# Layer 0's V products in two column groups per head pair, a reordered opening, and extra products of ones

## What was changed

For the three batches before the last one, `pair` replaces the four like-built blocks of steps: the V products of blocks 2 and 3 of the previous pair and its `z0` stand together after the first block of scores, and those of blocks 0 and 1 of this pair stand together ahead of the last block of scores. The maxima stand singly between the scores. In the opening, x is transferred first, only the modulation weights of the first norm are transferred and multiplied ahead of the first projection, the weights arrive in three transfers, the last step of the first layer norm is on VectorE, `gates` and `xp` of batch 0 come after the first scores, the maxima alternate with the products of V, and products of ones (not used by anything) are issued at four places. The last batch of layer 0 keeps its order, and layer 1 keeps its own.

```diff
@@ constants
-WARM = 11
+WARM, WARM_VE, WARM_RSTD, WARM_HT = 16, 6, 4, 4
@@ path_steps: a head pair of every batch but the last
+    def pair(k, p):
+
+        maxima, turned = ahead(k, p)
+        prev = (k, p - 1) if p else (k - 1, PAIRS - 1)
...
+        add(k, "sc0", p, 0)
+        beside("sc0")
+        if k == p == 0:
+            add(0, "gates")
+            add(0, "xp")
...
+        if prev[0] >= 0:
+            add(prev[0], "pv0", prev[1], 2)
+            add(prev[0], "pv0", prev[1], 3)
+            add(prev[0], "z0", prev[1])
...
+        steps.append(maxima[0])
+        add(k, "sc0", p, 1)
+        add(k, "sum0", p, 1)
+        steps.append(maxima[1])
+        beside("max1")
+        add(k, "sc0", p, 2)
+        add(k, "sum0", p, 2)
+        steps.append(maxima[2])
+        if p == 0 and k:
+            add(k, "v0", 0)
+        steps.append(maxima[3])
+        beside("max3")
+        if prev[0] >= 0:
+            add(prev[0], "zt", prev[1])
+        if p == 0 and k:
+            add(k, "v0", 1)
+        add(k, "pv0", p, 0)
+        add(k, "pv0", p, 1)
+        beside("pv")
+        add(k, "sc0", p, 3)
+        add(k, "sum0", p, 3)
+        steps.append(turned)
+        if prev[0] >= 0:
+            add(prev[0], "rzb", prev[1])
+            add(prev[0], "rz0", prev[1])
+        project(k, p)
+        beside("end")
@@ path_steps: the opening
-    for s in (("load",), ("init", 0), ("ln", 0), ("lnb", 0), ("init", 1), ("ht", 0), ("scb",),
-              ("proj0", 0), ("v0", 0), ("v0", 1), ("gates",), ("xp",)):
+    for s in (("load",), ("init", 0), ("ln", 0), ("init", 1), ("lnb", 0), ("init", 5), ("ht", 0), ("scb",),
+              ("init", 7), ("proj0", 0), ("v0", 0), ("max0", 0, 0), ("init", 6), ("max0", 0, 1), ("v0", 1),
+              ("max0", 0, 2), ("max0", 0, 3), ("proj0", 1), ("init", 2)):
         add(0, *s)
-    for i in range(4):
-        add(0, "max0", 0, i)
-    add(0, "proj0", 1)
-    add(0, "init", 2)
     add(0, "mt0", 0)
     for k in range(total):
         for p in range(PAIRS):
+            if k < last:
+                pair(k, p)
+                continue
@@ SyncE
-            sp.dma_start(craw, cT).then_inc(s_c, 16)
             sp.dma_start(xin[:, :, :], xv[0]).then_inc(x_in.sem, 16)
-            for l in range(2):
-                sp.dma_start(rawm.rearrange("p (l k) d -> p l k d", l=2)[:, :, 2 * l:2 * l + 2, :],
-                             wmod[:, :, 3 * l:3 * l + 2, :]).then_inc(s_mod, 16)
-            sp.dma_start(raw0, wqkv0).then_inc(s_wq, 16)
+            sp.dma_start(craw, cT).then_inc(s_c, 16)
+            sp.dma_start(rawm[:, 0:2, :], wmod[:, 0, 0:2, :]).then_inc(s_mod0, 16)
+            for q, landed in zip(w0_parts, s_wq):
+                sp.dma_start(raw0[:, q], wqkv0[:, q]).then_inc(landed, 16)
+            sp.dma_start(rawm[:, 4:6, :], wmod[:, 1, 0:2, :]).then_inc(s_mod, 16)
+            sp.dma_start(rawm.rearrange("p (l k) d -> p l k d", l=2)[:, :, 2:4, :],
+                         wmod[:, :, 3:5, :]).then_inc(s_mod, 16)
@@ ScalarE, init
+                for part in {1: (0, 1), 5: (2,)}.get(n, ()):
+                    act.wait_ge(s_wq[part], 16)
+                    q = w0_parts[part]
+                    act.activation(w0[:, 0, q], raw0[:, q], COPY).then_inc(s_whi, 1)
+                if n == 6:
+
+                    act.wait_ge(s_pm, 2)
+                    mp = O[:, 0:6 * B].rearrange("p (k b) -> p k b", k=6)
+                    act.activation(modc[:, 2::2, :], mp[:, 0::2, :], COPY).then_inc(s_modc, 1)
+                    act.activation(modc[:, 3::2, :], mp[:, 1::2, :], ID, bias=1.0).then_inc(s_modc, 1)
@@ VectorE
+            def lnb(ph, n):
+
+                if ph.k or n:
+                    return
+                dve.wait_ge(rstd_up[0].sem, rstd_up[0].at(ph.path, 0))
+                for c in range(NC):
+                    i = dve.tensor_scalar(nrm[:, c, :], xin[:, c, :], rstd[:, c:c + 1], shift[:, c:c + 1],
+                                          ALU.mult, ALU.add)
+                i.then_inc(nrm_up[0].sem, 1)
@@ TensorE
-            for _ in range(WARM):
-                mm(O[:, 0:P], ones[:, :], ones[:, :])
+            def busy(n):
+
+                for _ in range(n):
+                    mm(O[:, 0:P], ones[:, :], ones[:, :])
+
+            busy(WARM)
 
 
             pe.wait_ge(s_silu, 2)
-            pe.wait_ge(s_mod, 32)
-            mp = side[:, 0, 0:8 * B].rearrange("p (k b) -> p k b", k=8)
-            for k in range(8):
-                i = mm(mp[:, k, :], rawm[:, k, :], sT[:, k // 4, :])
+            pe.wait_ge(s_mod0, 16)
+            mp = side[:, 0, 0:2 * B].rearrange("p (k b) -> p k b", k=2)
+            for k in range(2):
+                i = mm(mp[:, k, :], rawm[:, k, :], sT[:, 0, :])
             i.then_inc(s_pm, 1)
+            pe.wait_ge(ve_up[0].sem, 1)
+            busy(WARM_VE)
+            pe.wait_ge(rstd_up[0].sem, 1)
+            busy(WARM_RSTD)
             pe.wait_ge(s_modc, 2)
...
+            def init(ph, n):
+
+                if n == 7:
+                    busy(WARM_HT)
+                if n == 6:
+                    pe.wait_ge(s_mod, 32)
+                    for k in range(6):
+                        i = mm(O[:, k * B:k * B + B], rawm[:, 2 + k, :], sT[:, (2 + k) // 4, :])
+                    i.then_inc(s_pm, 1)
```

More of the change, by code:

```diff
@@ L60, in ahead, with beside @@
         return [(first, ("max1", 0, i)) for i in range(8)], (first, ("mt1", 0))
+    def pair(k, p):
+        maxima, turned = ahead(k, p)
+        prev = (k, p - 1) if p else (k - 1, PAIRS - 1)
+        def beside(spot):
+            if k:
+                for s in {(1, "sc0"): [("out0",), ("ln", 1)], (1, "max1"): [("lnb", 1)], (2, "sc0"): [("ht", 1)],
+                          (2, "max3"): [("count",)],
+                          (3, "sc0"): [("full",)] if k == EARLY else []}.get((p, spot), ()):
+                    add(k - 1, *s)
+            for s in {(0, "sc0"): [("load",)], (1, "end"): [("ln", 0)], (2, "sc0"): [("scb",)],
+                      (2, "max1"): [("lnb", 0)], (2, "pv"): [("ht", 0)], (3, "max3"): [("gates",)],
+                      (3, "end"): [("xp",)]}.get((p, spot), ()):
+                add(k + 1, *s)
+        add(k, "sc0", p, 0)
[3 more added lines that the diff above has]
+            add(0, "xp")
+        if k == 0 and p in (1, 2):
+            add(0, "init", 2 + p)
+        if prev[0] >= 0:
+            add(prev[0], "pv0", prev[1], 2)
+            add(prev[0], "pv0", prev[1], 3)
+            add(prev[0], "z0", prev[1])
+        if 0 < PAIRS * k + p <= E1:
+            add(k, "expert", PAIRS * k + p - 1)
+        steps.append(maxima[0])
[25 more added lines that the diff above has]
+        beside("end")
     def project(k, p):
@@ L67, in after0 @@
     def after0(k, at):
[L69 to L78, removed]
+        between = {(1, 0): [("out0",), ("ln", 1)], (1, 1): [("lnb", 1)], (1, 2): [("ht", 1)], (1, 3): [("gate0",)],
+                   (2, 0): [("pos",)]}
         for s in between.get(at, ()):
@@ L109, in path_steps @@
                     add(k, "sum0", p, jc)
-                elif prev[0] >= 0:
+                else:
+                    if p == 0:
+                        add(prev[0], "pv0", prev[1], NC - 2)
                     add(prev[0], "pv0", prev[1], NC - 1)
-                if p == jc == 0 and k:
+                if p == jc == 0:
                     add(k, "v0", 0)
@@ L116, in path_steps @@
                     add(k, "pv0", p, jc - 1)
-                if k == 0 and (p, jc) in ((1, 0), (2, 0)):
-                    add(0, "init", 2 + p)
-                if jc == 1 and prev[0] >= 0:
+                if jc == 1:
                     add(prev[0], "z0", prev[1])
-                if jc == 1 and 0 < PAIRS * k + p <= E1:
-                    add(k, "expert", PAIRS * k + p - 1)
                 if jc in (1, 2):
@@ L127, in path_steps @@
                     steps.append(turned)
-                    if prev[0] >= 0:
-                        add(prev[0], "zt", prev[1])
+                    add(prev[0], "zt", prev[1])
+                    add(prev[0], "rzb", prev[1])
                     project(k, p)
[L131 to L138, removed]
+                after0(k - 1, (p, jc))
+                before1(first, (p, jc))
+            add(prev[0], "rz0", prev[1])
     groups = [(k, g) for k in range(first, total) for g in range(G)]
@@ L163, in path_steps @@
                         add(last, ("zt", "rz0")[jc - 2], PAIRS - 1)
+                    if n == 0 and jc == 2:
+                        add(last, "rzb", PAIRS - 1)
                     if n == 1:
@@ L414, in build_program @@
         Y = side[:, 0, :].rearrange("p (c d) -> p c d", c=NC)
-        s_wq = sem("loaded_w0")
+        s_wq = [sem(f"loaded_w0_{q}") for q in "qkv"]
         s_small = sem("loaded_small")
@@ L421, in build_program @@
         s_bo = sem("loaded_output_bias")
+        s_mod0 = sem("loaded_mod_columns0")
         s_mod = sem("loaded_mod")
@@ L487, in build_program @@
```

(39 more changed lines are left out.)

## The program it belongs to

```python
mod = (_silu(L0_c) @ L0_wmod).reshape(L0_c.shape[0], 6, 1, -1)
sa, ca, ga, sb, cb, gb = (mod[:, 0], ..., mod[:, 5])
h = _layernorm(x, axis=-1) * (1 + ca) + sa
# attention: 8 heads of 64
q, k, v = (h @ Wq, h @ Wk, h @ Wv), split into heads
sim = jnp.einsum('bhid,bhjd->bhij', q, k) * 64 ** -0.5
attn = jax.nn.softmax(sim, axis=-1)
out = jnp.einsum('bhij,bhjd->bhid', attn, v)
x = x + ga * (out.reshape(b, n, 512) @ Wout + bout)
```

## The kernel as it stood

| | before |
|---|---|
| time, median of 3 runs | 592.99 us (590.55 to 593.39) |
| time of the profiled execution | 592.99 us |
| its span on the slowest core (core 3) | 591.2 us |
| TensorE matmul busy | 555.2 us (94%) |
| VectorE busy | 377.1 us (64%) |
| ScalarE busy | 337.3 us (57%) |
| GpSimd busy | 268.8 us (45%) |
| granted TensorE clock, mean of core 3 | 0.974 |
| 0 to 20 us: TensorE busy, granted clock | 13.70 us, 0.74 |
| 20 to 65 us: TensorE busy, granted clock | 42.00 us, 0.92 |
| 65 to 140 us: TensorE busy, granted clock | 74.27 us, 1.00 |
| 65 to 140 us: VectorE, ScalarE, GpSimd busy | 53.69, 45.26, 43.11 us |

### Its profile

The page is one execution under the profiler, slowest core; times in us unless marked ns, Lnnn a source line. Parts: engine busy times, 40 slices in busy tenths (PEclk is TensorE's granted clock), DMA queues, the critical chain, the costliest instruction groups (busy, mean ns, idle before and its releaser), DMA issues.

```text
span 591.2 us, 8732 instructions; the slowest of 8 cores (584.6 to 591.2 us)
## 1 busy us (share of the span) xinstructions
PE 555.2 (94%) x3164; PEld 349.5 (59%) x3164; DVE 377.1 (64%) x684; ACT 337.3 (57%) x508; POOL 268.8 (45%) x223
## 2 busy tenths in 40 slices
PE   6799999999999999899989999999999997999997
PEld 5554546545554456444455445447667775888886
DVE  3547756786578746858676765894743357666556
ACT  3445764675467555455556456767466655556563
POOL 3145644565455644465222012405334445566664
PEclk7789999999999999989999799999999998999999
DMA  7205760000000000000000000000000000000000
GB/s 175 77 1 132 228 177 1 1 0 19 1 1 1 1 1 0 2 0 2 1 1 1 2 0 1 2 0 1 1 1 1 2 1 0 1 19 1 1 1 23
DMA packets 11168, 13.03 MB, mean 22 GB/s; under 512 B 1360, under 2 KB 8944, under 8 KB 11120
## 3 DMA queue, kind: packets, MB, share of 16 engines
q1 hardware_dynamic: 11120, 12.41, 7.6%
HBM read 11.86 MB, written 0.55 MB: 21 GB/s over the span
## 4 chain that ended last, share of the span: by engine, by line
PE 63%; DVE 18%; issue 8%; ACT 6%; POOL 2%; DMA 1%; SPq 0%; POOLq 0%; DVEq 0%; ACTq 0%
PE ring L1377 37%; PE O L1377 13%; PE Y L1377 9%; DVE nm L1213 3%; DVE nm L1086 3%; ACT nrm L850 2%; PE Y L1473 2%; DVE st L1058 1%; POOL rstd L742 1%; DMA Pt<-wmod 1%; DVE th L1288 1%; ACT th L979 1%; DVE acc L1347 1%; PE ring L1647 1%; POOL hs L810 1%
## 5 line engine op out<-in xcount | busy, mean ns | idle before, releaser
L810 POOL TENSOR_TENSOR hs<-hs,th 128x512 f32<-128x512 f32 x63 | 93.1, 1480 | 98.4 <-DVE th L1288 98.3
L1377 PE MATMUL O<-Pt,V 128*64 128x512 f32 (+1 forms) x512 | 104.4, 620 | 0.0
L878 ACT ACTIVATE Pt<-ring 128x1024 f32<-128x1024 f32 x64 | 65.4, 1022 | 59.6 <-PE ring L1377 58.2
L1377 PE MATMUL ring<-hT,w 128*128 128x512 f32 (+1 forms) x336 | 93.6, 415 | 2.3 <-ACT hT L843 1.0
L1288 DVE SCALAR_TENSOR_TENSOR th<-th,ring 128x512 f32<-128x512 f32 x64 | 44.0, 687 | 77.5 <-ACT th L979 77.1
L1086 DVE TENSOR_REDUCE nm<-ring 128x2 f32<-128x1024 f32 x64 | 75.2, 1220 | 26.9 <-PE ring L1377 26.7
L941 ACT ACTIVATE Pt<-ring 128x1024 f32<-128x1024 f32 x64 | 65.1, 1024 | 42.2 <-PE ring L1377 42.0
L1213 DVE TENSOR_REDUCE nm<-ring 128x2 f32<-128x1024 f32 x64 | 76.1, 1220 | 19.6 <-PE ring L1377 19.3
L1377 PE MATMUL ring<-qk 64*128 64x512 f32 x512 | 83.6, 436 | 4.4 <-DVE nm L1086 2.1
L756 POOL TENSOR_TENSOR PS<-PS,Pt 128x1024 f32<-128x1024 f32 x32 | 76.5, 2389 | 16.3 <-ACT Pt L878 15.6
L1377 PEld LDWEIGHTS ring<-qk 64*128 64x128 f32 x512 | 44.3, 189 | 51.8 <-issue 24.3
(11 more groups left out here) (203 smaller groups left out, 749.5 us busy)
## 6 DMA issues: line engine op xcount, KB each, us to landing
wgu<-wgu SPq DMA_DIRECT2D x8, 512.0 KB, 11.4
wd<-wd SPq DMA_DIRECT2D x8, 256.0 KB, 11.1
biasd<-tabx SPq DMA_DIRECT2D x1, 2048.0 KB, 13.7
xin<-x SPq DMA_DIRECT2D x4, 256.0 KB, 3.5
Pt<-wqkv SPq DMA_DIRECT2D x1, 768.0 KB, 8.5
Pt<-wmod SPq DMA_DIRECT2D x2, 256.0 KB, 6.3
out<-acc SPq DMA_DIRECT2D x4, 128.0 KB, 2.1
wgate<-wmod SPq DMA_DIRECT2D x2, 128.0 KB, 8.3
```

What stands on the lines that cost most here:

```text
L810: pool.tensor_tensor(hs[:, turn(ph, n), :], hs[:, turn(ph, n), :], th[:, n % 2, :], ALU.mult).then_inc(hs_up.sem, 1)
L878: act.activation(Pt[:, jc, :, :], unit(ph, "sc0", p, jc)[:, :, :], EXP, scale=SCALE0).then_inc(p0_up.sem, 1)
L1377: return pe.matmul(o, lhsT, rhs, start=start, stop=stop, **k)
```

## On the chip

The changed kernel took 583.55 us against 593.53 us for the kernel before on the same chip, medians of six runs each. A second measurement on another chip gave 581.69 against 592.53 us, a ratio of 0.9825 (0.9793 to 0.9856). The forecast was 583.0 us.

The account below looks back on a forecast made before the run. TensorE was taken to set the time in layer 0 (busy 74.27 of 75 us). 592.99 - 4.5 (opening) - 5 (column groups) - 1 (gaps) = 582.5 us, half a microsecond taken back: 583.0 us, range 577 to 589.5 us.

Parts of the forecast that it names:

- the opening: Start of the kernel: first projection about 2.5 us earlier, about 1 us from low clock, about 1 us from gates; 4.5 us.
- the pairs: Head pairs, twelve of sixteen reordered: 5 us from fewer column groups and 1 us from closed gaps, all on TensorE's path.
- column groups: Twelve head pairs go from four column groups to two: 24 round trips of about 0.2 us, 5 us.
- gaps: About a quarter us ahead of each transpose of the maxima closes, two V products standing between; with few others 1 us.
- half a microsecond taken back: Added back to the forecast time for the warm products and the sums of probabilities.
- The modulation weights as what holds the first projection: Opening: first products wait for modulation transfers, 7.08 us after issue; a quarter first, first projection about 2.5 us earlier.
- the layer norm as the path once they are cut: Opening: with a quarter of the modulation products made first, the layer norm becomes the path, its last step on VectorE.
- The clock: Opening: warm products and maxima laid between the value products should save about 1 us of low clock.
- The gates: Opening: taking the gates out from ahead of the four maxima should save about 1 us more.
- the way to a slower kernel: Twelve pairs: TensorE waits 1.2 us each for VectorE's maxima or GpSimd's sums, 597 us; chance of slower 0.05.

## Afterwards

### Why the prediction was right, and where its terms were not

The main cause of the measured outcome is the opening. With the changed opening alone, and the pairs in their old order, the kernel took 586.65 us against 592.41 us: 5.8 of the 10 us. The order of the pairs gives most of the rest: 2.7 us behind the second pair (178.2 us before on six of the eight cores, 175.5 us after on all) and 0.6 us in the first pair, together 3.3 us, or 3.3 to 4.1 us by the ratios of the times.

The forecast had 4.5 us for the opening, 6 us for the pairs (5 for column groups, 1 for gaps) and half a microsecond taken back, in all 10 us and 583.0 us. The total met the 583.55 us measured because two terms were off in opposite directions: the opening gave 5.8 us (4.4 us on the average core and 5.4 us on the latest by the second pair, the point described below) instead of 4.5 us, and the pairs 3.3 to 4.1 us instead of 6 us. That the sum came out within 0.6 us is luck.

Below, a point of time that both orders have serves as a marker: the start of ScalarE's copy of the transposed maxima of the second pair in the first batch, called the second pair. Products of ones are products whose result nothing uses; the change has them in four places of the opening, the kernel before in one.

- The modulation weights as what holds the first projection, and the layer norm as the path once they are cut: right. On core 3 the transposes start at 10.00 us instead of 13.64 us and the first projection at 11.60 instead of 15.72 us, 4.1 us earlier. That core is the extreme: the average of the eight is 2.1 us, with 0.2 us on one core. I had said 2.5 us. With the products of ones cut back to the old eleven, the transfers and the order alone gained 3.0 us, averaged over the cores up to the second pair; the new order of the first pair, which that run keeps, has 0.6 us of it by the run with the old order.
- The clock, sized at 1 us: too small. The granted clock was 0.50 on core 3 from 10 to 18 us and again from 26 to 32 us, and is 1.00 in all of the opening now. Taking the added products of ones out of the change costs 2.0 us up to the second pair and 2.1 to 2.8 us of the time by the ratios; adding them alone to the kernel before moved the second pair by 2.8 us on average but the time only by 1.4 us (ratio 0.9976, 0.9958 to 0.9994), as a later stretch of waits lowered the clock of three cores again (0.66 and twice 0.83 from 20 to 30 us). 0.50 and 1.00 are the two levels of 1.2 and 2.4 GHz. The Trainium skill (TensorE: Matmul & The Clock Gate, "What's actually happening") says that the throttled state is the default and activity releases it; the runs agree, with the clock at 0.50 after a wait of 4.26 us and 1.00 where products of ones fill that wait.
- The gates (a small product and three steps of VectorE, 0.95 us) taken from ahead of the four maxima for about 1 us: not shown. They did not leave the chain of waits; on core 3 they stood in it from 21.90 to 22.85 us and stand in it from 25.34 to 26.28 us now, ahead of a maximum for which TensorE waits 0.58 us. No run changes their place alone.
- I had sized the opening on one core's rows, but the metric is the slowest core. The second pair starts 5.0 us earlier on average and 5.9 us earlier on the latest core, as the cores differed by 3.7 us at that point before (36.63 to 40.29 us) and differ by 1.2 us now (33.11 to 34.35 us).
- Column groups at 0.2 us a round trip, 24 of them, 5 us: the mechanism was right and the size too large. Over eleven of the twelve pairs TensorE's busy time on core 3 falls from 174.69 to 171.68 us, 3.0 us or 0.14 us for each of 22 groups. The price of a group was near the mark: with one more group in each of eleven pairs, and nothing else changed, pairs with unchanged waits were 0.17 us longer and the busy time rose by 0.19 us a group. What was counted wrong is what goes away with it. The timelines show 0.10 us at each change of the array's layout, also between row groups and the whole array, and in the second batch eight groups less took away ten changes (42 to 32) and not sixteen. The Trainium skill (TensorEngine Tiling (Array Packing), "Key Properties") states that changing the tiling mode drains TensorE; the 0.10 us at each change fit that, though the trace does not show what TensorE does in them.
- The gaps ahead of the transposes of maxima closing for 1 us: this step failed. They closed, but other waits opened. TensorE's idle time in the second batch rose from 0.49 to 1.07 us, with four waits of 0.16 us for VectorE's maxima ahead of the third block of scores and one of 0.4 us for ScalarE. Net, that batch gained 0.64 us where the forecast had about 2. Over eleven pairs the waits ahead of the transposes went from 1.5 to 0.2 us, and new ones of 2.2 us ahead of scores and 1.3 us for ScalarE came in.
- What I named as the way to a slower kernel, waits for maxima that eat the gain, was the right mechanism at 0.15 us of idle time a pair instead of the 1.2 us named. How near it lies was seen when one V product of each pair was moved ahead of the next scores: 4.3 us lost, of which eleven times 0.17 us, 1.9 us, is the column group. The copies of the maxima on core 3 account for 3.4 us of the 4.3 (178.85 against 175.49 us), so some 1.5 us of it are waits, one of which grew from 0.16 to 0.78 us (TensorE's idle time in these pairs rises by 1.3 us).
- Not foreseen: 1.66 us of TensorE's waits for two results of VectorE (`gates` and `flag`) in the last pair of the third batch are gone. Releasing the gates' buffer earlier is not what did it, since with the old order of pairs the early release left 1.62 us. It came with the new order. The gates now stand behind the product that had waited for them, and two V products stand ahead of the one that had waited for `flag`; the two moves were not run apart. It is most of the 1.7 us that the third batch and the pair behind it gained, and of the 2.7 us of all pairs behind the second: what the forecast named, column groups and gaps, nets 1.1 us of these.

What stays open: the order of pairs was not run with the old opening, so that the two parts add up is seen from the traces of the change and of its opening alone only. Nor was the old step order of the opening run with the new transfers, so what the shorter transfer, the place of the gates and the alternation of maxima with products of V give each is not known. With one more group a pair, 0.9 of the 4.3 us lost lie outside the pairs compared and were not followed.

### What to carry to other kernels

A wait at the start of a kernel costs twice: once for itself, and once for the half clock at which the work behind it runs, here 2 us for the opening and unequally on the eight cores, of which the slowest counts. Cutting the first transfer to what the first product needs and filling the wait that is left are separate gains, 3 and 2 us of the second pair's start here. Putting products of one array layout together saves 0.10 us at each change of layout that really goes away; count the changes in both orders, and not the groups. It also takes away the cover that the products gave to the chains of other engines; read both from the trace, busy time and idle time apart, since here 3.0 us of the first cost 1.9 us of the second.

### What the runs showed of the hardware that I had not expected

- After the long wait the clock stayed at 0.50 while TensorE was working again: with few products of ones it was 0.50 from 8 to 18 us on core 3, TensorE had work again from 10.75 us and was fully busy from 14 us on.
- The first products of ones are slow though the record shows a granted clock of 1.00: eleven of them took 4.73 us (0.43 us each) in the kernel before, and ten took 2.62 us (0.26 us each) at 7 to 10 us in the change.
- The record of the clock seems to miss a low clock later too. In the change with fewer products of ones, core 4 has a granted clock of 1.00 in all of the first 34 us, but its first six projection matmuls have 2.90 us, as those of core 3 at 0.50, and 2.04 us in the change itself; the four transposes ahead of them have 1.09 us instead of 0.63 us. So where a clock of 1.00 is read, compare the durations of like products as well.
- The later drops of the clock do not go with the change. In the profiled execution after it, core 1 had 0.93 between 290 and 340 us and ended at 582.1 us, core 2 had 0.97 there and ended at 577.8 us; but core 3 had 0.97 there too and ended at 581.2 us. The part of the kernel behind the last batch's second pair takes 368.9 to 372.9 us on the eight cores after the change and 369.3 to 372.7 us before; that now is most of the spread between the cores.
